# Order of work around a mixer's output: half the tokens at a time, gate part earlier, low-stage products on VectorE

### What is the reference?

```python
x = x + mixer(layernorm(x)); x = x + ffn(layernorm(x)); x = x + attention_block(layernorm(x)); x = x + ffn(layernorm(x))

def mixer(x):
    delta = shifted(x) - x
    xl = tanh((x + delta * xp_mu) @ xp_W1.T)
    mur, muw, muk, muv, mug = per_channel(xl) @ xp_W2 + x_bias
    r, k, v = (x + delta * mur) @ r_W.T, (x + delta * muk) @ k_W.T, (x + delta * muv) @ v_W.T
    w = -exp(tanh((x + delta * muw) @ w_A.T) @ w_B.T + w_b)
    g = tanh((x + delta * mug) @ g_A.T) @ g_B.T + g_b
    o = scan(r, k, v, w, bonus)             # h = h * exp(w) + k v ; 4 heads
    o = (o - mean(o)) * rsqrt(var(o) + EPS) * gn_w + gn_b
    return (o * (g * sigmoid(g))) @ o_W.T

def ffn(x):
    h = gelu(butterfly(x @ W_exp + b_exp, up_weights) + up_bias)      # 1024 wide, 10 stages of 2x2 products
    return butterfly(h, down_weights) @ W_con + b_con + down_bias
```

### What was edited?

The mixer's tail is walked in two halves of 256 tokens: normalization, transposes, scale and bias, gate multiplication, projection, addition. `turned_out`, `gated` and ScalarE's part of `ogt` take a half of the tokens with both channel chunks, where they took a chunk with all tokens, and the projection `ao(t)` waits for its own half. The gate products and their ScalarE part (`g`) stand between two levels of the scan's scores, with VectorE's part as a step of its own (`gates`). The last high stage of the down matrix (`hd(2,..)`) stands among the first up products, together with the attention bias. The transposes `tw` stand around the projection's halves. The low-stage products of the down side are done by VectorE, not GpSimd, and later. Buffers move so that the new order has no overlaps.

```diff
-    A(7,0) A(7,1) A(7,2) A(7,3) rows hu(2,0) hu(2,1) hu(2,2) kt(0) kt(1) kt(2) kt(3)
-    s(0) s(1) s(2) hu(2,3) hu(2,4) hu(2,5) o(0) hu(2,6) hu(2,7) o(1) norm(N,0) norm(N,1) upb g ogt(0) ogt(1)
-    low(down,0) low(down,1) low(down,2) low(down,3) low(down,4) low(down,5)
-    tw(0) tw(1) tw(2) tw(3) hd(2,0) hd(2,1) hd(2,2) ao(0) ao(1) back(0) norm(F,0) hd(2,3) hd(2,4) hd(2,5)
-    zt(F,0) biases back(1) table(gelu) hd(2,6) norm(F,1) hd(2,7) xbf clear_maxes selections
+    A(7,0) A(7,1) g A(7,2) A(7,3) gates rows hu(2,0) hu(2,1) kt(0) kt(1) kt(2) kt(3) hu(2,2)
+    s(0) s(1) s(2) hu(2,3) o(0) hu(2,4) norm(N,0) o(1) hu(2,5) norm(N,1) ogt(0) hu(2,6) hu(2,7) upb ogt(1) ao(0)
+    tw(0) tw(1) back(0) ao(1) tw(2) tw(3) norm(F,0) low(down,0) low(down,1) low(down,2) low(down,3) back(1)
+    zt(F,0) norm(F,1) hd(2,0) hd(2,1) hd(2,2) table(gelu) low(down,4) low(down,5)
 """
 FFN = """
-    up(F,0,0) up(F,0,1) zt(F,1) fin(0) fin(1) up(F,0,2) up(F,0,3) up(F,1,0) clear_values up(F,1,1) up(F,1,2)
+    up(F,0,0) up(F,0,1) hd(2,3) hd(2,4) zt(F,1) up(F,0,2) hd(2,5) hd(2,6) hd(2,7) up(F,0,3) fin(0) fin(1) biases
+    clear_maxes xbf up(F,1,0) selections clear_values up(F,1,1) up(F,1,2)
     up(F,1,3)
...
-        bias_rows = xl0[:, 0:NG // 2 * P].rearrange("p (c n) -> p c n", n=P)
+        bias_rows = gtanh.rearrange("p c t -> p (c t)")[:, 0:NG // 2 * P].rearrange("p (c n) -> p c n", n=P)
+        zf = delta[:, :, :].rearrange("p c t -> p (c t)").rearrange("p (t d) -> p t d", t=NT)
...
-        low_mats = {"down": big[:, 12:14, :].rearrange("p a t -> p (a t)"),
+        low_mats = {"down": scores[:, 0:2, :, :].rearrange("p h c k -> p (h c k)"),
...
                 elif kind == "clear_values":
+                    pool.wait_ge(high_ready["hd"].h, N_HIGH)
...
                 elif kind == "ogt":
-                    c = at[0]
-                    evac(("ogt", c), ogate[:, c, :], oaff_ready, ACT.Identity, scale=col("gn_w", c),
-                         bias=col("gn_b", c))
+                    hf = at[0]
+                    act.wait_ge(*filled_count(("ogt", hf)))
+                    for c in range(NC):
+                        ins = nc.scalar.activation(ogate[:, c, hf * HT:(hf + 1) * HT], bank(("ogt", hf))[:, c * HT:(c + 1) * HT],
+                                                   ACT.Identity, scale=col("gn_w", c), bias=col("gn_b", c))
+                    ins.then_inc(*one(oaff_ready))
...
-            def gated(c):
-
-                dve.wait_ge(*after(oaff_ready, c + 1))
-                dve.wait_ge(*after(gate_ready, c + 1))
-                nc.vector.tensor_tensor(ogate[:, c, :], ogate[:, c, :], gate[:, c, :],
-                                        ALU.mult).then_inc(*one(og_ready))
+            def gated(hf):
+
+                cs = slice(hf * HT, (hf + 1) * HT)
+                dve.wait_ge(*after(oaff_ready, hf + 1))
+                dve.wait_ge(*after(gate_ready, NC))
+                nc.vector.tensor_tensor(ogate[:, :, cs], ogate[:, :, cs], gate[:, :, cs], ALU.mult).then_inc(*one(og_ready))
...
+            def low_products_down(i):
+
+                if i == 0:
+                    dve.wait_ge(*loaded(low_down_in))
+                dve.wait_ge(low_ready.h, LOW - 1 + i)
+                n = 2 << i
+                before = factors["down"][:, 0:2 * NF] if i == 0 else low_partial("down", i - 1)
+                new = factors["down"][:, NF * (2 * n - 2):NF * (4 * n - 2)]
+                nc.vector.tensor_tensor(low_partial("down", i).rearrange("p (m two) -> p m two", two=2),
+                                        before.unsqueeze(2).to_broadcast([P, NF * n, 2]),
+                                        new.rearrange("p (m two) -> p m two", two=2), ALU.mult).then_inc(*one(low_ready))
...
-            def turned_out(c):
-                ps = take(("ogt", c))
-                for t in range(NT):
-                    if c == 0:
-                        pe.wait_ge(*after(z_ready["N"], t + 1))
-                    ins = nc.tensor.transpose(ps[:, t * P:(t + 1) * P], on[:, t, c * P:(c + 1) * P], ident[:, :])
-                ins.then_inc(*filled(("ogt", c)))
+            def turned_out(hf):
+                ps = take(("ogt", hf))
+                for a in range(2):
+                    t = 2 * hf + a
+                    pe.wait_ge(*after(z_ready["N"], t + 1))
+                    for c in range(NC):
+                        ins = nc.tensor.transpose(ps[:, c * HT + a * P:c * HT + (a + 1) * P], on[:, t, c * P:(c + 1) * P],
+                                                  ident[:, :])
+                ins.then_inc(*filled(("ogt", hf)))
...
-                    pe.wait_ge(*after(og_ready, NC))
+                    pe.wait_ge(*after(og_ready, at[0] + 1))
```

More of the change, by code:

```diff
@@ L526, in copied @@
                 "o": lambda t: (z_ready["N"], 2 * t + 2),
-                "ogt": lambda c: (oaff_ready, c + 1),
+                "ogt": lambda hf: (oaff_ready, hf + 1),
                 "ao": lambda t: (ao_ready, t + 1),
@@ L717, in divided_by, with low_products_up @@
                     nc.gpsimd.tensor_tensor(osum[t - 1], osum[t - 1], osum[t], ALU.add).then_inc(*one(attn_ready))
-            def low_products(kind, i):
-                table, base = (low_up_in, 0) if kind == "up" else (low_down_in, LOW - 1)
+            def low_products_up(i):
                 if i == 0:
-                    pool.wait_ge(*loaded(table))
-                if base + i > 0:
-                    pool.wait_ge(low_ready.h, base + i)
+                    pool.wait_ge(*loaded(low_up_in))
+                else:
+                    pool.wait_ge(low_ready.h, i)
                 n = 2 << i
[L727 to L737, removed]
+                before = factors["up"][:, 0:2 * NF] if i == 0 else low_partial("up", i - 1)
+                new = factors["up"][:, NF * (2 * n - 2):NF * (4 * n - 2)]
+                nc.gpsimd.tensor_tensor(low_partial("up", i).rearrange("p (t two n) -> p t two n", two=2, n=n),
+                                        before.rearrange("p (t n) -> p t n", n=n).unsqueeze(2).to_broadcast([P, NF, 2, n]),
+                                        new.rearrange("p (t two n) -> p t two n", two=2, n=n),
                                         ALU.mult).then_inc(*one(low_ready))
@@ L747, in _ @@
                     mixed(*at)
-                elif kind == "low":
-                    low_products(*at)
+                elif kind == "low" and at[0] == "up":
+                    low_products_up(at[1])
                 elif kind == "fold" and folded_on(tuple(at))[0] == 0:
@@ L1366, in value_bias_rows @@
                 dve.wait_ge(*loaded(attn_w_in))
-                dve.wait_ge(*filled_count(("x5", 3, 1)))
+                dve.wait_ge(*after(gate_ready, NC))
                 for c in range(NG // 2):
@@ L1379, in _ @@
                     high_stage_done(kind, *at)
+                elif kind == "low" and at[0] == "down":
+                    low_products_down(at[1])
                 elif kind == "fin" and at[0] < 2:
@@ L1399, in _ @@
                     blended(*at)
-                elif kind == "g":
+                elif kind == "gates":
                     gates()
@@ L1449, in _ @@
                     elif tag == "F":
-                        norm("F", hf, rows(xa), zx)
+                        norm("F", hf, rows(xa), zf)
                     elif tag == "M":
@@ L1903, in _ @@
                     else:
-                        turn(tag, hf, zx if tag in "AF" else z, z_ready[tag])
+                        turn(tag, hf, {"A": zx, "F": zf}.get(tag, z), z_ready[tag])
                 elif kind == "xl":
```

### What does the profiler show before the change?

The page is one execution under the profiler, slowest core; times in us unless marked ns, Lnnn a source line. Parts: engine busy times, 40 slices in busy tenths (PEclk is TensorE's granted clock), DMA queues, the critical chain, the costliest instruction groups (busy, mean ns, idle before and its releaser), DMA issues.

```text
span 264.5 us, 6151 instructions; the slowest of 8 cores (261.0 to 264.5 us)
## 1 busy us (share of the span) xinstructions
PE 226.5 (86%) x2523; PEld 172.7 (65%) x2523; DVE 194.9 (74%) x387; ACT 123.0 (46%) x265; POOL 81.5 (31%) x86
## 2 busy tenths in 40 slices
PE   7698998574978496999989898887899969998994
PEld 2354345463757375899948665554457769997994
DVE  1846998889969988994588868879636895459631
ACT  2138799131783816651325265666472445014310
POOL 4394550000003712900161817106192740014000
PEclk9799999798688859999999999999999997999999
DMA  6899971000000097000000000000000000000011
GB/s 153 247 277 307 261 126 51 36 5 2 5 2 2 2 223 251 2 0 2 0 1 1 4 0 2 0 2 0 2 2 0 0 2 0 1 2 0 2 39 42
DMA packets 9964, 13.64 MB, mean 52 GB/s; under 512 B 1200, under 2 KB 8272, under 8 KB 9936
## 3 DMA queue, kind: packets, MB, share of 16 engines
q1 hardware_dynamic: 9936, 13.25, 18.3%
HBM read 12.72 MB, written 0.52 MB: 50 GB/s over the span
## 4 chain that ended last, share of the span: by engine, by line
PE 46%; DVE 15%; ACT 7%; issue 6%; POOL 1%; POOLq 0%; DVEq 0%; ACTq 0%
PE ring L1598 11%; PE ring L1581 9%; DVE maxes L1261 4%; PE attn_out L1798 4%; PE ring L1566 3%; PE attn_out L1865 2%; PE ring L1718 2%; PE ring L1809 2%; PE ring L1703 2%; PE ring L1773 2%; PE ring L1749 2%; DVE hidden_low L1358 1%; PE ring L1834 1%; DVE hidden_high L1356 1%; ACT scores_t L888 1%
## 5 line engine op out<-in xcount | busy, mean ns | idle before, releaser
L687 POOL TENSOR_TENSOR rstd<-rstd,minus_half 128x2 f32<-128x2 f32 (+1 forms) x12 | 9.5, 791 | 105.2 <-DVE rstd L1067 86.0
L1261 DVE TENSOR_REDUCE maxes<-ring 128x2 f32<-128x512 f32 (+6 forms) x36 | 24.5, 739 | 5.5 <-PE ring L1731 5.5
L1358 DVE TENSOR_TENSOR hidden_low<-decay_blocks,hidden_high 128x512 fp32r<-128x512 f32 x24 | 20.3, 847 | 0.8
L908 ACT ACTIVATE decay_blocks<-ring,up_bias 128x256 f32<-128x256 f32 x32 | 13.5, 472 | 14.0 <-PE ring L1581 14.0
L1598 PE MATMUL ring<-w_down,hidden_high 128*128 128x256 f32 x64 | 18.3, 286 | 0.3 <-DVE hidden_low L1358 0.3
L1598 PE MATMUL ring<-w_down,hidden_low 128*128 128x256 f32 x64 | 18.1, 283 | 0.0
L1598 PE MATMUL ring<-w_down_low,hidden_high 128*128 128x256 f32 x64 | 18.1, 283 | 0.0
L1581 PE MATMUL ring<-z_t_low,w_up 128*128 128x256 f32 x64 | 18.0, 282 | 0.0
L1865 PE MATMUL attn_out<-zeros 128*128 128x512 bf16 x55 | 16.3, 450 | 1.2 <-DVE zeros L1052 1.2
L1356 DVE CAST hidden_high<-decay_blocks 128x512 fp32r<-128x512 f32 x24 | 12.4, 518 | 6.2 <-ACT decay_blocks L908 6.2
L1638 PE MATMUL ring<-big 128*32 128x32 f32 (+2 forms) x768 | 9.1, 198 | 8.7 <-issue 7.9
(11 more groups left out here) (221 smaller groups left out, 688.9 us busy)
## 6 DMA issues: line engine op xcount, KB each, us to landing
w_mlp<-in_wm SPq DMA_DIRECT2D x2, 1024.0 KB, 8.5
w_mlp<-in_w_exp_t SPq DMA_DIRECT2D x1, 1028.0 KB, 12.1
v_ones<-in_w_con SPq DMA_DIRECT2D x1, 1024.0 KB, 16.2
w_mlp<-in_low_up SPq DMA_DIRECT2D x1, 1016.0 KB, 8.3
w_attention<-in_low_down SPq DMA_DIRECT2D x1, 1016.0 KB, 10.5
x_in<-in_x SPq DMA_DIRECT2D x1, 512.0 KB, 5.0
w_k<-in_wk SPq DMA_DIRECT2D x1, 512.0 KB, 9.6
w_r<-in_wr SPq DMA_DIRECT2D x1, 512.0 KB, 10.1
```

The source lines that it names most:

```text
L908: ins = nc.scalar.activation(hidden_f32[:, n % HIDDEN_RING, a, :], bank(key)[:, a * HT:(a + 1) * HT], ACT.Gelu, bias=col("b1", m) if tag = ...
L1261: nc.vector.tensor_reduce(maxes[:, t % 2, qt, MAX_ROW[gs[0]]:MAX_ROW[gs[-1]] + 1:step], src, AX_X, ALU.max).then_inc(*one(maxs))
L1358: nc.vector.tensor_tensor(low, src, high.bitcast(F32), ALU.subtract).then_inc(*one(hidden_low))
```

### How fast was the old version?

| | before |
|---|---|
| median of 3 runs | 266.22 us (264.72 to 268.04) |
| profiled execution, its own time | 266.33 us |
| its span on the slowest core, core 7 | 264.5 us |
| TensorE, VectorE, ScalarE, GpSimd busy | 226.5, 194.9, 123.0, 81.5 us |
| mean granted TensorE clock of core 7 | 0.948 of full speed |

### Did it help?

Slower: a run takes 4.4% more time than it did.

The changed kernel takes 278.78 us (median of 4 runs, 278.69 to 279.37). Against the kernel before, 267.13 us in the same comparison, the ratio is 1.0443, with a 95% interval of 1.0397 to 1.0489: by that ratio 11.8 us slower. The profiled execution took 278.71 us, with a span of 276.9 us on its slowest core, core 4, and a mean granted clock of 0.919 there.

The account below looks back on a forecast made before the run. Before the up products, a serial hand-over between engines was taken to bind the kernel, not any one engine. A 1.5 us gain and 3.5 us loss summed to +2 us, giving 268 us, range 262 to 273.

Parts of the forecast that it names:

- The gate part out of the mixer's tail: Gate work moved from before the first projection to the score levels; projection starts near 91 instead of 92.55, gaining 1.5 us.
- the scan's outputs: Among the score levels, ScalarE's eight gate pieces push these back by about 2.5 us: 3.0 less one scaling moved behind.
- The projection's matmuls: First projection on TensorE: its eight matmuls took 3.8 us at granted clock 0.62, and much the same was expected.
- the prediction's way to the other side: Busier TensorE keeps full clock, projections take about 1.9 not 3.8 us, rests hide; 261 us. Chance 0.14 faster by over 2%.
- The first up product: Start of the dense up products: 9 to 10 us behind the first projection's end, where it came 6 us behind.
- the sum: Whole change: -1.5 us for the earlier projection, +3.5 us for the worse order behind it, together +2 us.
- The low products: Behind the first projection: work moved to VectorE, an estimated 3 us.
- the up matrix's transposes: Behind the second projection; two of the matrix's rests need them, before the net's normalization. All rests: 2.5 us of VectorE.
- the later fold of the down matrix: Behind the first up products: may add a short wait, with no size given.
- GpSimd's absence beside VectorE: With the low products moved from GpSimd to VectorE, this gives something back; no size given.

### Why was the prediction wrong?

The changed kernel took 278.78 us, where 268 us was forecast. The main cause is the place of the down matrix's last high stage. Among the first up products VectorE finishes it at 119.35 us, and TensorE, which needs it for the fold, stands still for 6.0 us. With this part alone undone (the stage ahead of the first projection) the kernel took 1.4% more than before in place of 4.4%; with the late stage, and the fold behind it, put into the kernel before and no other step moved, it took 3.4% more.

- The gate part out of the mixer's tail was to bring the first projection forward by 1.5 us. It came 0.75 us earlier (91.80 against 92.55). Counted from ScalarE's first copy of score blocks, at 67.92 us before and 68.33 us after, it is 1.2 us. The early gate part did push ScalarE's last copies back (they end at 78.82 us, before at 77.09), by 1.3 us by that count, where 2.5 us were forecast for the scan's outputs behind them.
- The projection's matmuls were to stay slow. Those of the first half did: 3.47 us after 3.80. The eight of the second half took 1.89 us, about the 1.9 us that the prediction's way to the other side gave each half at full clock.
- The first up product was to come 9 to 10 us behind the first projection's end in place of 6. It came 10.2 us behind it (105.44 less 95.27), 3.0 us later than before. So far the sum nearly held: 3.0 us, where it had 2. Its reasons were part of the path. The low products cost 3.1 us of VectorE as estimated, but only the first four, 1.1 us, stood ahead of the first up product. The second addition to x and its statistics stood there too, 1.9 us (102.71 to 104.59) that the prediction did not name. The price of the up matrix's transposes stays open: with them and the high stage in the old order the ratio was 1.020, where the stage ahead alone gave 1.014.
- The step that failed is the later fold of the down matrix. The prediction said that it "may add a short wait", and gave it no number. It was 6.0 us, and the fold behind it took 5.38 in place of 3.70 us since TensorE's clock had fallen in the wait (1.00 from 110 to 115 us, 0.60 from 115 to 120). The sum was there to be made. From the first up product on VectorE owed, up to the end of the stage, a normalization (1.1 us), eight pieces of the stage (3.4), two low products (1.9), three splits of hidden values (3.3) and one rest (0.7): 10.4 us in its changed order, by the durations without slowing. TensorE came to the fold 8.0 us after its first up product (113.45 less 105.44). The difference, 2.4 us, is the wait that stayed with GpSimd held back, 2.5 us; GpSimd's slowing made it 6.0.
- GpSimd's absence beside VectorE, with the low products moved off it, was to give something back. The opposite counted: GpSimd's addition to x and its casts ran beside VectorE while the fold hung on it. Held back until the stage was done, they left a wait of 2.5 us in place of 6.0.
- TensorE's clock was weighed for the projection alone. The first 24 up matmuls took 4.76 us, and the next 24 took 2.82. They began at half the clock, and TensorE had been busy for 0.67 of the five microseconds ahead of 105 us.

The forecast of 268 us had the direction, and a sum of +2 us; the measured change is +11.8 us. About 8 us of the difference is what undoing the late stage gives back (4.43 less 1.41 points of 267 us).

### What carries over to other kernels?

When work is moved off the busy stretch of one engine, find the next step that needs all of it, and add up what the engine owes ahead of that step, in its own order, with the slow durations that the trace shows beside GpSimd. A wait of a few microseconds costs TensorE more than itself, since the matmuls behind it start at half the clock: 1.7 us on this fold. And a gain on a path is only worth the distance to the next wait on it: with the high stage early and the net's first transposes put ahead of the second addition as well, TensorE came to the attention bias 2.7 us earlier and waited 3.31 us for a weight load, because that load is issued only when the low products are done. That kernel took 2.9% more than the one before, the one with the stage early alone 1.4%.

### What was unexpected of the hardware?

An operation of VectorE of one form and size took 0.42 us alone and 2.39 us while GpSimd worked on 128x1024 values; one of two inputs went from 0.69 to 1.41 us. With GpSimd held back both were at 0.43 and 0.69 us at the same place. The Trainium skill ("GPSIMD Engine Reference", section "1. Specifications") lists GpSimd's interfaces to SBUF as shared with VectorE, with contention for VectorE's instructions in a two-port mode or with two SBUF inputs; these durations agree that GpSimd holds VectorE up. Which form lost more went by GpSimd's operation: beside its addition the cast took 2.39 us and, with the high stage put early, a subtraction 2.79 us; beside its casts, 1.25 and 1.41 us.

With the high stage and the net's first transposes both put forward, a wait of 3.31 us for a transfer was followed by matmuls at half the clock (0.50 from 120 to 125 us): 4 matmuls of the bias took 2.07 us and 48 up matmuls 7.24 us, and 1.13 and 5.63 us with the stage forward alone and hardly a wait there. So that wait cost about 2.5 us behind it on top of the 3.3 us that it lasted.
